# Gate and normalisation of a layer's outputs in three parts, two of them inside the last chunk of its recurrence

## The diff under test

Parts of 32, 28 and 26 rows replace those of 32, 32 and 22. The first two are gated, centred, scaled and stored inside the last chunk of the recurrence, at given slots, with each reciprocal in four pieces; the third follows the recurrence. The picks run 4 steps behind in place of 8. `yn` has its own room and holds only the 86 rows that are not zero; the zeros are written once into `yn_in`, the buffer of one pair. The weight preparation no longer waits for the second root, and uses bank 4 in place of bank 6. The core of the diff:

```diff
+            yield from ((0, 32), (32, 28), (60, N_OUT - 60))        # gate_chunks
 # GpSimd
-            pool.memset(yn, 0.0).then_inc(yn_zero, 1)
+            pool.memset(yn_in, 0.0).then_inc(yn_zero, 1)
 # VectorE
+            def gate_times(n_):
+                a, n = gate_plane(n_)
+                lo, hi = a // 2, (a + n) // 2
+                v.wait_ge(o_ready, (6, 9, 4 * (CHUNKS - OUT_CHUNK) + 1)[n_])
+                v.wait_ge(extra_ready, CHUNKS - OUT_CHUNK + n_)
+                v.tensor_tensor(oT[:, 2 * lo + 1:2 * hi:2, :], oT[:, 2 * lo + 1:2 * hi:2, :], extra[:, lo:hi, :], ALU.add).then_inc(extra_ready, 1)
+                v.wait_ge(extra_ready, CHUNKS - OUT_CHUNK + n_ + 1)
+                v.wait_ge(g_sig, n_ + 1)
+                v.tensor_tensor(c3(gate[n_][:, :n * NB]), oT[:, a:a + n, :], c3(gate[n_][:, :n * NB]), ALU.mult).then_inc(g_gated, 1)
+            def gate_reciprocal(n_, i):
+                a, n = gate_plane(n_)
+                cut = slice(n * NB * i // 4, n * NB * (i + 1) // 4)
+                v.wait_ge(g_std, n_ + 1)
+                v.reciprocal(gsq[n_][:, cut], gsq[n_][:, cut]).then_inc(g_rstd, 1)
+            def gate_scale(n_):
+                j, n = list(gate_chunks())[n_]
+                v.wait_ge(g_rstd, 4 * n_ + 4)
+                v.scalar_tensor_tensor(yn[:, :, j:j + n].rearrange("p b t -> p t b"), c3(bank[6][:, :n * NB]), col[:, LNW:LNW + 1],
+                                       c3(gsq[n_][:, :n * NB]), ALU.mult, ALU.mult).then_inc(g_done, 1)
+            def gates(slot):
+                if slot == 7:
+                    gate_times(0)
+                if 14 <= slot <= 17:
+                    gate_reciprocal(0, slot - 14)
+                if slot == 18:
+                    gate_scale(0)
+                    gate_times(1)
+                if 25 <= slot <= 28:
+                    gate_reciprocal(1, slot - 25)
+                if slot == 29:
+                    gate_scale(1)
...
                     ahead(coefficients, c, turns(c, 0, k))
+                    if c + 1 == CHUNKS:
+                        gates(2 * k)
                     finish(0, c, i, k)
                     ahead(coefficients, c, turns(c, 1, k))
+                    if c + 1 == CHUNKS:
+                        gates(2 * k + 1)
...
+            gate_times(2)
+            for i in range(4):
+                gate_reciprocal(2, i)
+            gate_scale(2)
-            v.scalar_tensor_tensor(wt[:], bank[6][:, 0:P], 1.0 / P, K("ident"), ALU.mult, ALU.add).then_inc(prep_cp, 1)
+            v.scalar_tensor_tensor(wt[:], bank[4][:, 0:P], 1.0 / P, K("ident"), ALU.mult, ALU.add).then_inc(prep_cp, 1)
 # ScalarE
-                    i = 4 * (c - OUT_CHUNK) - 2 + n - 1              # o_take
+                    i = 4 * (c - OUT_CHUNK) - 2 + n
...
+                    o_take(0)                                        # last chunk
+                    gate_f1(0)
+                    gate_sigmoid(0)
+                    o_take(1)
+                    gate_square(0)
+                    gate_f1(1)
+                    gate_std(0)
+                    gate_sigmoid(1)
+                    o_take(2)
+                    gate_f1(2)
+                    gate_square(1)
+                    gate_sigmoid(2)
+                    o_take(3)
+                    gate_std(1)
...                                                                  # behind the recurrence
+            gate_square(2)
+            gate_std(2)
...
-            a.wait_ge(g_done, len(list(gate_chunks())))
+            a.wait_ge(yn_zero, 1)
...
+                if isinstance(n, int) and n == 0:
+                    a.wait_ge(g_done, len(list(gate_chunks())))
-                a.activation(yn_in.rearrange("p (b t) -> p b t", b=PAIR), yn[:, bass.ds(n * PAIR, PAIR), :], ACT.Copy).then_inc(G["in_ready"], 1)
+                a.activation(yn_in.rearrange("p (b t) -> p b t", b=PAIR)[:, :, 0::3], yn[:, bass.ds(n * PAIR, PAIR), :], ACT.Copy).then_inc(G["in_ready"], 1)
 # TensorE
+                u = 4 * (c - OUT_CHUNK) + slot // 8                  # picks
+                if u:
+                    if slot % 8 == 0:
+                        pe.wait_ge(qs_ready[0], 4 * u)
+                        pe.wait_ge(qs_ready[1], 4 * u)
+                    pick(u - 1, slot % 8)
...
+            def gate_center(g):
+                n = list(gate_chunks())[g][1]
+                pe.wait_ge(g_gated, g + 1)
+                if g:
+                    pe.wait_ge(g_done, g)
+                mm(bank[6][:, :n * NB], K("center"), gate[g][:, :n * NB]).then_inc(g_c, 1)
+            def gate_mean(g):
+                n = list(gate_chunks())[g][1]
+                pe.wait_ge(g_sq, g + 1)
+                mm(bank[7][:, :n * NB], K("mean"), gsq[g][:, :n * NB]).then_inc(g_var, 1)
...
+                        if c + 1 == CHUNKS and slot in (10, 20):
+                            gate_center(slot // 10 - 1)
+                        if c + 1 == CHUNKS and slot in (12, 23):
+                            gate_mean(slot // 23)
...
+            last = 4 * (CHUNKS - OUT_CHUNK) - 1
+            for h in range(CHAINS):
+                pe.wait_ge(qs_ready[h], 4 * (last + 1))
+            for v in range(D0):
+                pick(last, v, 8)
             for h in range(CHAINS):
                 pe.wait_ge(q_done[h], 1)
-            for i, n in ((last, 8), (last + 1, 8), (last + 2, 1)):
-                for v in range(D0):
-                    pick(i, v, n)
+            for v in range(D0):
+                pick(last + 1, v, 1)
+            gate_center(2)
+            gate_mean(2)
             mm(bank[0][:], u1t[:], v1[:])
             for m in range(FB):
                 mm(bank[1][:, m * P:(m + 1) * P], u2t[:, m * P:(m + 1) * P], v2[:])
-            pe.wait_ge(g_std, 2)
```

More of the change, by code:

```diff
@@ L68 @@
 DIAG = P // BASE
-WORK = 33776 + 1024
+WORK = 33776 + 1024 + NB * N_OUT
 def constants():
@@ L208, in layers_kernel @@
         assert CHUNK >= GATE_T
-        assert taken[0] <= WORK - 2 * NB * NT
-        taken[0] = WORK - 2 * NB * NT
+        assert taken[0] <= WORK - 2 * NB * NT - NB * N_OUT
+        taken[0] = WORK - 2 * NB * NT - NB * N_OUT
         vm = [carve(DS, CHAINS, H0, D0) for _ in range(2)]
-        yn = vm[1].rearrange("p d c h k -> p (d c h k)").rearrange("p (b t) -> p b t", t=NT)
-        assert CHUNK * NB * D0 == NB * NT
+        yn = carve(NB, N_OUT)
         S = [sb(f"S{h}", [P, BH, D0]) for h in range(CHAINS)]
@@ L267, in layers_kernel @@
         x_out = carve(TILES, P)
-        assert taken[0] <= WORK - NB * NT
+        assert taken[0] <= WORK - NB * N_OUT
         bcol = sb("bcol", [P, TILES, H1])
@@ L459, in gate_chunks, with gate_plane @@
         def gate_chunks():
[L460 to L464, removed]
+            yield from ((0, 32), (32, 28), (60, N_OUT - 60))
+        def gate_plane(n_):
+            j, n = list(gate_chunks())[n_]
+            return FIRST_OUT - OT_T0 + j, n
         @block.sync
@@ L746, in finish @@
                 v.tensor_reduce(S[h][:], z[:], AX.X, ALU.add).then_inc(s_ready[h], 1)
+            c3 = lambda x: x.rearrange("p (t b) -> p t b", b=NB)
+            def gate_times(n_):
[13 more added lines that the diff above has]
+            def gate_scale(n_):
+                j, n = list(gate_chunks())[n_]
+                v.wait_ge(g_rstd, 4 * n_ + 4)
[13 more added lines that the diff above has]
+                    gate_scale(1)
             ahead(coefficients, -2, range(SLOTS // 2, SLOTS))
@@ L1057, in o_half, with gate_cols, gate_f1, gate_sigmoid @@
                 a.activation(oT[:, i * 8:i * 8 + 8, :], c3(bank[2 + i % 2][:, 0:P]), ACT.Copy).then_inc(o_ready, 1)
+            def gate_cols(n_):
+                return slice(0, list(gate_chunks())[n_][1] * NB)
+            def gate_f1(n_):
+                a.wait_ge(g_f1, n_ + 1)
+                a.activation(f1s[:, gate_cols(n_)], bank[4][0:D0, gate_cols(n_)], ACT.Copy).then_inc(g_f1s, 1)
+            def gate_sigmoid(n_):
+                a.wait_ge(g_z, n_ + 1)
+                a.activation(gate[n_][:, gate_cols(n_)], bank[5][:, gate_cols(n_)], ACT.Sigmoid).then_inc(g_sig, 1)
+            def gate_square(n_):
+                a.wait_ge(g_c, n_ + 1)
+                a.activation(gsq[n_][:, gate_cols(n_)], bank[6][:, gate_cols(n_)], ACT.Square).then_inc(g_sq, 1)
+            def gate_std(n_):
+                a.wait_ge(g_var, n_ + 1)
+                a.activation(gsq[n_][:, gate_cols(n_)], bank[7][:, gate_cols(n_)], ACT.Sqrt, bias=eps[:, 0:1]).then_inc(g_std, 1)
             early(0, False, lambda n: None)
@@ L1074, in _ @@
                 else:
[L1075 to L1083, removed]
+                    o_take(0)
[12 more added lines that the diff above has]
+                    gate_std(1)
+            for i in range(4 * (CHUNKS - OUT_CHUNK) - 2, 4 * (CHUNKS - OUT_CHUNK)):
                 o_half(i)
@@ L1341, in picks @@
                 slot = 2 * k + h
[L1342 to L1352, removed]
```

(20 more changed lines are left out.)

## The computation

```python
_, o = jax.lax.scan(step, S0, (to_time(q), to_time(k), to_time(v), to_time(a), to_time(log_f)))
o = jnp.moveaxis(o, 0, 1)
z = jnp.zeros_like(o)
out3 = jnp.stack([z, z, o], axis=2).reshape(B, 3 * N, H, HD)
out = out3[:, -N:].reshape(B, N, D)
gate = jax.nn.sigmoid(x @ Wo1 @ Wo2)
out = out * gate
mu = jnp.mean(out, axis=-1, keepdims=True)
var = jnp.mean((out - mu) ** 2, axis=-1, keepdims=True)
out = (out - mu) * jax.lax.rsqrt(var + LN_EPS) * ln_w
return out @ Wout
...
x = _layernorm(x + attention(x))      # then a feed-forward layer, a gated delta rule, and a last mixing layer
```

## Baseline

| what | us |
|---|---|
| median of 3 runs | 972.28 (971.81 to 972.34) |
| the profiled execution, its own time | 967.8 |
| span of its profile | 966.0 |
| last state reduction of the recurrence (L746) starts | 447.45 |
| last scaling of the outputs (L784) starts | 477.57 |
| first matmul of the second stage starts | 480.15 |
| matmuls of the weight preparation, first group (`v,u1t`, `v,u2t`, `C,W`) | 466.21 to 469.31 |
| copies of the prepared weights (L1097 to L1100) | 469.35 to 470.78 |
| product (L777), square (L1091), root (L1094) of 512 columns | 0.69, 0.60, 0.68 |
| idle time of VectorE before L742 in 395 to 412 us, once per step | 0.50 to 1.22 |
| matmuls of the weight preparation, second group (`C,dft`) | 470.82 to 472.04 |

### One profiled run, no edit

How to read it: one execution, slowest core, us unless ns; L and a number is a source line. 1 busy time by engine, 2 the same in 40 slices (tenths; PEclk the granted TensorE clock), 3 DMA queues, 4 the chain that set the end, 5 groups by cost and what they waited for, 6 DMA issues and landing times.

```text
span 966.0 us, 11093 instructions
## 1 busy us (share of the span) xinstructions
PE 753.9 (78%) x3700; PEld 499.9 (52%) x3700; DVE 625.4 (65%) x1556; ACT 296.1 (31%) x465; POOL 377.5 (39%) x422
## 2 busy tenths in 40 slices
PE   2687877877787988898557688888899898869574
PEld 2344343434354666567323446575757575747462
DVE  0368787877786667664623666777777787766452
ACT  1542324232333230010324233434343433412110
POOL 0367677666678888775001111112121212111000
PEclk9788899889997999999677789999999999979595
DMA  5111010101010100000000000001010101010100
GB/s 209 11 23 22 1 22 1 22 1 22 1 23 0 22 0 1 1 1 0 1 0 0 2 11 3 11 3 21 2 22 0 22 1 22 2 22 2 22 12 12
DMA packets 62724, 13.82 MB, mean 14 GB/s; under 512 B 52928, under 2 KB 62224, under 8 KB 62416
## 3 DMA queue, kind: packets, MB, share of 16 engines
q1 hardware_dynamic: 62672, 13.18, 6.7%
HBM read 7.93 MB, written 5.24 MB: 14 GB/s over the span
## 4 chain that ended last, share of the span: by engine, by line
PE 32%; issue 23%; DVE 22%; POOL 15%; DMA 3%; ACT 2%; SPq 2%; POOLq 0%; DVEq 0%; ACTq 0%
PE bank L1199 21%; PE bank L1330 5%; POOL Z L576 3%; PE bank L1336 3%; DVE S L746 3%; POOL Z L573 3%; DVE Z L738 2%; DVE work L805 2%; POOL rn L625 2%; POOL rstdF L618 1%; SPq L505 1%; DVE work L844 1%; DVE work L857 1%; DVE work L841 1%; POOL work L523 1%
## 5 line engine op out<-in xcount | busy, mean ns | idle before, releaser
L1199 PE MATMUL bank<-work 128*128 128x128 f32 (+4 forms) x1280 | 151.3, 290 | 53.8 <-DVE work L866 18.7
L1199 PEld LDWEIGHTS bank<-work 128*128 128x128 f32 (+2 forms) x1280 | 126.7, 179 | 94.3 <-issue 21.7
L1199 PE MATMUL bank<-work,C 128*128 128x128 f32 (+5 forms) x448 | 160.4, 470 | 17.3 <-DVE work L886 5.4
L1330 PE MATMUL bank<-Z,C 128*128 128x512 f32 x160 | 98.8, 703 | 46.2 <-POOL Z L573 46.1
L1199 PEld LDWEIGHTS bank<-work,C 128*128 128x128 f32 (+1 forms) x448 | 89.1, 216 | 69.5 <-issue 28.6
L573 POOL TENSOR_TENSOR Z<-S,work 128x576 f32<-128x576 f32 x80 | 102.8, 1286 | 50.0 <-DVE S L746 49.6
L746 DVE TENSOR_REDUCE S<-Z 128x64 f32<-128x320 f32 (+1 forms) x176 | 106.9, 608 | 13.0 <-DVE Z L742 0.5
L618 POOL TENSOR_TENSOR rstdB<-vepsB,halfpow 128x4 f32<-128x4 f32 x16 | 16.1, 1008 | 191.9 <-DVE vepsB L800 191.9
L576 POOL TENSOR_TENSOR Z<-S,work 128x320 f32<-128x320 f32 x96 | 75.4, 785 | 27.1 <-DVE S L746 26.6
L1336 PE MATMUL bank<-Z,C 128*128 128x256 f32 x192 | 67.6, 436 | 21.5 <-POOL Z L576 21.3
L738 DVE TENSOR_TENSOR Z<-bank,work 128x512 f32<-128x512 f32 x80 | 54.9, 686 | 37.5 <-PE bank L1330 35.9
(11 more groups left out here) (181 smaller groups left out, 1298.5 us busy)
## 6 DMA issues: line engine op xcount, KB each, us to landing
xtb<-in_xT_dram SPq DMA_DIRECT2D x1, 2048.0 KB
values<-work SPq DMA_DIRECT2D x8, 256.0 KB, 2.3
work<-values SPq DMA_DIRECT2D x32, 64.0 KB, 3.1
out_dram<-work SPq DMA_DIRECT2D x8, 256.0 KB, 2.4
C<-in_consts_dram SPq DMA_DIRECT2D x1, 1536.0 KB
blocks<-work SPq DMA_DIRECT2D x64, 8.0 KB, 1.5
work<-blocks SPq DMA_DIRECT2D x64, 8.0 KB, 1.7
W<-in_mats_dram SPq DMA_DIRECT2D x1, 896.0 KB
```

What stands on the lines that cost most here:

```text
L1199: return pe.matmul(o, w, x, start=start, stop=stop)
L1330: nc.tensor.matmul(bank[h][:].rearrange("p (n y) -> p n y", y=RANK), K("sum8"), Z4[h][:, :, :, 0:RANK].rearrange("p b v y -> p (b v) y"), ...
```

## A guess before measuring

The prediction took a serial tail of 33 us behind the recurrence as the bound: 18 us gained there, less 5 us of delay in the last chunk and 1 for picks, net 12, so 972.3 - 12 = 960 us, range 954 to 967.

## On the chip

About level: a run takes 0.42% less time than it did.

| | before | after |
|---|---|---|
| median of 20 runs, us | 971.8 | 967.6 |
| ratio, 95% interval | | 0.9958 (0.9944 to 0.9972) |
| the profiled execution, its own time, us | 967.8 | 967.25 |
| span of its profile, us | 966.0 | 965.5 |
| first to last state reduction (L746) of the last chunk, us | 403.03 to 447.45: 44.42 | 402.79 to 456.68: 53.89 |

The kernel became faster by 0.42%, about 4.1 us (0.28 to 0.56%, 2.7 to 5.4 us). In the two traces the stretch that was changed is 3.65 us shorter: the tail gives back 13.1 us, and the recurrence's last chunk takes 9.5 of them. The spans of the two profiles differ by only 0.5 us, since the second stage, whose code the change hardly touches, took 485.9 us in the profiled execution before and 489.2 in the one after.

The account below looks back on a forecast made before the run.

Parts of the forecast that it names:

- a serial tail of some 33 us: Between the recurrence's last step and the second stage: nothing else advances in these 33 us; only a third stays after the change.
- the table load of 1.28 us: In the tail: this load falls away, since the second part leaves the root's table loaded.
- the weight preparation: In the tail: so far hidden behind the reciprocals, it ends about 1 us behind the third part's chain.
- the tail's length: From the recurrence's end to the second stage: some 15 us after the change, 18 us gained.
- The terms that the prediction lists: In the tail: picks 4.5 us, copy and addition 0.5, product 0.6, two matmuls 1.1 each, square 0.5, root 0.6, reciprocal 2.8, scaling 0.9.
- The third part's centre and mean matmuls: In the tail, on 416 columns: 1.1 us for each of the two matmuls.
- the chunk's cost: In the recurrence's last chunk: 5 us of delay from the inserted VectorE and TensorE work together.
- the pauses: VectorE's gaps in the last chunk, 0.5 to 1.2 us once per step: they take up half of its about 10 us inserted work.
- TensorE's four centre and mean matmuls: In the last chunk: about 3.4 us of TensorE work, counted within the 5 us of delay shared with VectorE.
- The eight picks: Moved into the earlier chunk of the recurrence: they cost about 1 us.
- The way to the slower side: On the recurrence's chain: VectorE 10, matmuls 3.4, picks 5 add to 18.4 us against 18; at or above 973 us; slower 0.03.

## Afterwards

### Why the prediction was right in its direction and wrong in its size

The main cause: the part of the gate and normalisation that was moved into the recurrence's last chunk lengthened that chunk by 9.5 us (44.4 to 53.9), and this took back most of the 13.1 us that the shorter tail behind the recurrence had won. Of the 9.5 us, 5.7 stand where VectorE's instructions were inserted, 2.0 where TensorE's matmuls were, and 1.3 go with a lower TensorE clock. The prediction had 18 us for the tail and 5 for the chunk, so it missed by about as much in either (4.9 and 4.5 us).

- The prediction said that a serial tail of some 33 us behind the recurrence bounds the kernel there and that two of the three parts leave it. That held: the stretch from the last state reduction to the second stage went from 32.7 to 19.6 us, and the table load of 1.28 us left it. (That nothing else advances in the tail was not so even before: the weight preparation's matmuls ran there from 466.2 to 472.0 us, which the prediction itself counts as hidden.) The Trainium skill, in "ScalarE: Activation LUTs", section "What ACT_TABLE_LOAD costs", gives about 2.66 us for a switch, the load and a drain; the trace of before shows 1.28 us and the next activation 0.02 us behind it, so 1.28 is what left the tail. The load did not vanish: it stands in the last chunk now, at 444.07 us, and VectorE waited 0.70 us for the root behind it.
- The first step that failed is the tail's length: it was to take 15 us and took 19.6, so its gain of 18 us was 13.1. The terms that the prediction lists add up to 13.6 us; the rest of the 15 is not derived. It had the weight preparation (the matmuls and copies that form `w1`, `w2` and `wt` for the second stage) end 1 us behind the third part's own chain, from its picks to its scaling. It ended 3.7 us behind: with the preparation moved ahead of the recurrence, the stretch took 15.8 us. The preparation's first matmuls took 3.1 us before, at full clock; after, they ran at half clock and took 5.8 us, and these 2.7 us are as much as lies between 1 and 3.7. The third part's centre and mean matmuls, at half clock too, took 3.5 us in place of the 2.2 counted.
- The second step that failed is the chunk's cost, 5 us for VectorE and TensorE together. The size for VectorE alone was about right: the pauses, 0.5 to 1.2 us once per step, were to take up half of about 10 us of its inserted work; its busy time grew by 9.56 us, and the stretches with that work by 5.7, so the pauses took up some 3.8. With VectorE's inserted instructions cut to 16 columns each (32 for the product), those stretches came within 0.6 us of the kernel before. Why no more fits: the pauses lie ahead of one of the two chains only. A piece of 0.94 us ahead of the other lengthened its slot by 0.7 us. A step of both chains took 2.63 us at the end of the chunk before and after; with a piece of the reciprocal in either slot it took 3.45, with VectorE never waiting for more than 0.1 us.
- TensorE's four centre and mean matmuls, 3.4 us of work, were counted into the same 5 us, that is, at nothing beside VectorE's. They cost 2.0 us where they stand. With VectorE's instructions short and the clock full, cutting these matmuls to 16 columns, with the root behind them, shortened the chunk by 2.3 us.
- The clock was not in the sum at all. In the stretch with the second pair of these matmuls it fell to half for a part of the time, and the stretch took 9.56 us; with VectorE's instructions cut the clock stayed full and the same stretch took 8.23.
- The remaining 0.4 us of the chunk's growth lie ahead of the first inserted instruction. With the weight preparation moved to the start, which leaves this chunk as it is, they are absent (9.04 us in that stretch, against 9.03 before the change), so they are not a cost of the inserted work.
- The eight picks (matmuls that gather outputs) that move into an earlier chunk were to cost 1 us. That chunk, the sixth, took 56.1 us before at a granted clock of 0.88, and 55.3 to 55.7 at 0.91 in the five kernels with the new order of picks. No cost shows, though the clock was a little lower before.
- The way to the slower side, that all the inserted work adds up on the recurrence's chain, came true for some 60% of VectorE's and of TensorE's work, and not for the picks.

Sum of the two changed stretches as measured: 13.1 - 9.5 = 3.6 us, against 4.1 us (2.7 to 5.4) by the medians. The runs agree with it: with VectorE's instructions short the kernel took 0.9896 of the time before, with the matmuls short as well 0.9864.

That VectorE's longer instructions make the clock fall is argued and not shown by itself. Nor was it tried to put the pieces only into the slots that have a pause.

### What to carry to other kernels

Idle time of an engine inside a dependency loop is only partly free room: if the loop waits for that engine in every turn, work beyond the pause that really stands ahead of the next needed instruction lengthens the loop. Look for the pauses slot by slot, with the releaser beside each, and not at the busy share; count the work of each engine by itself. And where a length agrees with an added busy time, see in which turns it grew before calling one the cause of the other: here 9.5 and 9.6 us agreed by chance. When a long serial stretch is shortened, ask what was hidden behind it and what will now end last, and price that at the clock it will have there. Moving it to the start is no cure by itself; the start has a critical path too.

### What the runs showed of the hardware

In the last chunk the granted clock was 1.00 before and 0.94 after. It stayed at 0.94 with the added matmuls cut to 16 columns and with the weight preparation moved to the start, and was 1.00 again in both kernels with VectorE's instructions cut. In the changed kernel, behind the longest insertion of VectorE (scaling, addition and product, 431.76 to 433.93 us), TensorE waited 0.45 and 1.08 us, and from 435.30 us it ran at half clock; the state's own matmuls, 0.70 us for a pair at full clock, then took 1.22:

```profile
435.30:438.71 3.41, 2.98 (x6) 1.95 (x7) 1.39 (x3) 0.22 (x1) 2.43 (x5) 0.50 0.00 0
```

```profile
434.33 0.33 PE L1383 MATMUL bank<-C,work 128*128 128x128 f32 x1 [0.45 <-DVE Z L742]
435.74 1.22 PE L1386 MATMUL bank<-Z,C 128*128 128x256 f32 x2 [1.08 <-POOL Z L576]
```

So the six traces fit a chain from VectorE's work over TensorE's waits to its clock, but they do not prove it: in the chunk before, with the same instructions, the clock was 1.00 in two of the five changed kernels and 0.91 in three. Nor does half clock always cost time: from 448.95 to 452.36 us, among the second part's pieces, TensorE ran at half clock, and the time from one state reduction to the next was 1.63 us there, as in the kernel with the matmuls cut, where the clock was full.
